# A two-layer graph kernel: scatters without staging, waits by groups of four chunks, and other shares of ScalarE

### What is the reference?

```python
# layer 1, on h = relu(layernorm(x)); twice: 4 heads of 64, then 1 head of 256
z = einsum('ni,hoi->nho', h, W1)
e = leaky(es[src] + ed[dst])                 # es, ed: z times a1
alpha = segment_softmax(e, dst)
m = segment_sum(alpha[:, :, None] * z[src], dst)
h1 = elu(m)
z2 = h1 @ W2.T                               # then the same softmax and sum, one head
x = x + out
# layer 2, on h = relu(layernorm(x)), normalized over the nodes
a_in  = segment_sum((h @ W_in + b_in)[src] * edge_weight, dst)
a_out = segment_sum((h @ W_out + b_out)[dst] * edge_weight_n2, src)
xi, hh = concat(a_in, a_out) @ W_x2i + b_x2i, h @ W_h2h
gate = sigmoid(i_i + h_i); new = tanh(i_n + h_n)
x = x + new + gate * (h - new)
```

### What does the change do?

- The scatters are written out one after another. They read `back_at` and `back_w` directly, with no staging, no loop and no wait for a free half.
- A third table, `lands`, holds for each item the number of the group of four chunks in which its chunk lies, plus one. In the second aggregation SyncE waits for each group of four chunks in order and counts it; TensorE waits before every fourth item for the count that `lands` gives for the fourth item on. Before, it waited at item n for chunk n's group.
- In the first aggregation ScalarE weighs all four heads, and VectorE copies the weights' five columns, in items of odd place; in the others ScalarE does two heads and the copy, and VectorE two heads, as before.
- The sums of the first aggregation are set to zero by GpSimd, after the rows' tables are written, and no longer by VectorE at the head of that stage.
- The first four loads of rows of the first softmax go out on ScalarE's queue.
- The stores of `h_tab` all go out on ScalarE's queue, in three pieces for each part; SyncE kept one of them before, ahead of its two loads of blocks.
- Small buffers share space with others.

```diff
+                c(v.tensor_scalar(slot[:], jcol[:], 0.25, -0.45, ALU.mult, ALU.add))
+                c(v.tensor_scalar(slot[:], slot[:], ROUND, ROUND - 1.0, ALU.add, ALU.subtract))
+                c(v.tensor_copy(four_i[:], slot[:]))
...
                 def load(n, b, r):
+                    if layer == 1 and isinstance(n, int) and n < WAYS:
+                        return
...
+            if layer == 1:
+                @block.scalar
+                def _(act):
+                    for n in range(WAYS):
+                        nc.scalar.dma_start(rows_l[:, n, :], rows_of(row_local, n)).then_inc(s_rows[n], 16)
+                        nc.scalar.dma_start(rows_o[:, n, :], rows_of(row_other, n)).then_inc(s_rows[n], 16)
...
-                    nc.scalar.activation(scaled[:, k % SEL, D:WA], w_all[...], ACT.Copy)
-                    for h in range(HH):
+                    if k % 2 == 0:
+                        nc.scalar.activation(scaled[:, k % SEL, D:WA], w_all[...], ACT.Copy)
+                    for h in range(HH if k % 2 == 0 else HEADS):
...
-                dve.wait_ge(table_read, 32)
-                nc.vector.memset(into, 0.0)
-                dve.drain().then_inc(s_zeroed, 1)
...
+                    if k % 2:
+                        nc.vector.tensor_copy(scaled[:, k % SEL, D:WA], w_all[...]).then_inc(s_scaled_dve, 1)
+                        return
...
+            @block.sync
+            def _(sp):
+                for n in range(0, EC, 4):
+                    sp.wait_ge(s_rows[n % R // 4], 64 * ((EC - 1 - n % R) // R + 1) + n // R * 64 + 64)
+                    sp.sem_inc(s_fours, 1)
...
+                    if k % 4 == 0:
+                        pe.wait_ge(s_fours, pe.value_load(it_d["lands"][0:1, bass.ds(n + 3, 1)], min_val=1, max_val=EC // 4))
                     at = places[0][k % 13] * (D + 1)
                     pe.wait_ge(s_sel, n + 1)
                     pe.wait_ge(s_added, n + 1)
-                    landed(pe, n, k, r, 64 * ((EC - 1 - k) // R + 1))
...
-                def half(g, r, h, first_use):
-                    if not first_use:
-                        pool.wait_ge(s_free[h], r * (16 * HALF_B) + first * 16 * HALF_B)
-                    at = (g * 2 + h) * HALF_B
-                    nc.gpsimd.tensor_copy(stage_bp[:, h, :], back_at[:, bass.ds(at, HALF_B)]).then_inc(s_stage, 1)
-                    nc.gpsimd.tensor_copy(stage_bw[:, h, :], back_w[:, bass.ds(at, HALF_B)]).then_inc(s_stage, 1)
-                    pool.wait_ge(s_stage, r * 4 + (2 * h + 2 + first * 4))
-                    pool.sem_inc(s_turn, 1)
-                    for k in range(HALF_B):
-                        nc.gpsimd.indirect_dma_start(back, bass.IndirectOffsetOnAxis(ap=stage_bp[:, h, k:k + 1], axis=0),
-                                                     stage_bw[:, h, k:k + 1], None).then_inc(s_free[h], 16)
...
+                for n in range(first, last):
+                    nc.gpsimd.indirect_dma_start(back, bass.IndirectOffsetOnAxis(ap=back_at[:, n:n + 1], axis=0),
+                                                 back_w[:, n:n + 1], None).then_inc(s_back, 16)
...
                 spread_rows(pool, ahead)
+                nc.gpsimd.memset(acc[0:TN, :], 0.0).then_inc(s_sums_clear, 1)
                 firsts_out(pool)
...
-                for i in range(PARTS):
-                    sp.wait_ge(s_n, 2 * PARTS + i + 1)
-                    store_part(sp, i, 0, 64)
                 sp.wait_ge(s_sent, 1)
...
-                    for lo, hi in ((64, 112), (112, TN)):
+                    for lo, hi in ((0, 64), (64, 112), (112, TN)):
                         store_part(nc.scalar, i, lo, hi)
```

More of the change, by code:

```diff
@@ L31 @@
 BP = EC // 4
-HALF_B = 28
 DUMP = NT * 128 * NB * TN
@@ L40 @@
 EPS = 1e-5
-assert EC % (2 * HALF_B) == 0 and EC % 8 == 0 and BP <= 128 and DUMP + EP < 1 << 24
+assert EC % 8 == 0 and BP <= 128 and DUMP + EP < 1 << 24
 assert R % SEL == 0 and SEL % 13 == 0 and NI % R == 0 and EC >= R
@@ L196, in build @@
         row_other = dram("row_other", (NI * CH,), BF16)
-        tile_tab, slot_tab = dram("tile_tab", (NI,), I32), dram("slot_tab", (NI,), I32)
+        tile_tab, slot_tab, land_tab = (dram(k, (NI,), I32) for k in ("tile_tab", "slot_tab", "land_tab"))
         edge_tab = dram("edge_tab", (2, IP))
@@ L225, in build @@
         back_w = sb("back_w", [128, EC])
-        stage_bp = sb("stage_bp", [128, 2, HALF_B], I32)
-        stage_bw = sb("stage_bw", [128, 2, HALF_B])
         first_i = sb("first_i", [128, NB - NT + 1], I32)
@@ L236, in build @@
         it_d["slots"] = sb("dst_slots", [1, NI], I32)
+        it_d["lands"] = sb("dst_lands", [1, NI], I32)
         chunk_ix = sb("chunk_ix", [128, EC], I32)
@@ L389, in items @@
         def items(block, scope, name, recs, counts, it):
-            t25 = [sb(f"{name}_b{i}", [128, NT], F32, scope) for i in range(8)]
+            t25 = [t[:, i * NT:(i + 1) * NT] for t in (incl, off) for i in range(4)]
             start, end, sc, ec, n, ib, dl, tmp = t25
@@ L399, in items @@
             slot_i = sb(name + "_slot_i", [IP, IQ], I32, scope)
+            four_i = sb(name + "_four_i", [IP, IQ], I32, scope)
             rows = rec_all[0:IP, :].rearrange("p (q n) -> p q n", q=IQ)
@@ L404, in items @@
             loc_b = place[0:IP, 0:IQ * CH // 2].bitcast(BF16).rearrange("p (q s) -> p q s", q=IQ)
-            lo_b = sb(name + "_lo_b", [IP, IQ, CH], BF16, scope)
+            lo_b = place_i[0:IP, 0:IQ * CH // 2].bitcast(BF16).rearrange("p (q s) -> p q s", q=IQ)
             prev = sb(name + "_prev", [IP, 2], F32, scope)
@@ L504, in spread_rows @@
                 pool.dma_start(slot_tab.rearrange("(p q) -> p q", q=IQ), slot_i[:]).then_inc(s_t, 16)
+                pool.dma_start(land_tab.rearrange("(p q) -> p q", q=IQ), four_i[:]).then_inc(s_t, 16)
                 pool.wait_ge(s_rw, 1)
@@ L511, in spread_rows @@
                 between(0)
-                pool.wait_ge(s_t, 32)
+                pool.wait_ge(s_t, 48)
                 pool.dma_start(it["tiles"][:], tile_tab.rearrange("(o n) -> o n", o=1)).then_inc(s_tl, 16)
                 pool.dma_start(it["slots"][:], slot_tab.rearrange("(o n) -> o n", o=1)).then_inc(s_tl, 16)
+                pool.dma_start(it["lands"][:], land_tab.rearrange("(o n) -> o n", o=1)).then_inc(s_tl, 16)
                 pool.wait_ge(s_ed, 32)
@@ L522, in _ @@
             def _(sp):
-                sp.wait_ge(s_tl, 64)
+                sp.wait_ge(s_tl, 80)
             def turn(pe):
@@ L733, in load @@
                     sp.dma_start(rows_o[:, b, :], rows_of(row_other, n)).then_inc(s_rows[b], 16)
-                staggered(sp, NG, ((load, 0),), ways=WAYS)
+                if layer > 1:
+                    staggered(sp, NG, ((load, 0),), ways=WAYS)
+                else:
+                    with sp.Fori(1, NG // WAYS) as i:
+                        for b in range(WAYS):
+                            load(i * WAYS + b, b, i)
+            if layer == 1:
[4 more added lines that the diff above has]
+                        nc.scalar.dma_start(rows_o[:, n, :], rows_of(row_other, n)).then_inc(s_rows[n], 16)
             @block.vector
@@ L935, in add_item, with aggregate_heads @@
             nc.vector.tensor_tensor(o, o, bank[k % 4][0:TN, 0:W], ALU.add).then_inc(s_added, 1)
-        def aggregate_heads(block, scope, name, table, matches, late, table_read):
-            s_scaled_act, s_scaled_dve, s_sel, s_product, s_added, s_zeroed, s_turn = (
-                sem(name + k) for k in ("_half", "_use", "_sel", "_mm", "_add", "_z", "_turn"))
+        def aggregate_heads(block, scope, name, table, matches, late, s_zeroed):
+            s_scaled_act, s_scaled_dve, s_sel, s_product, s_added, s_turn = (
+                sem(name + k) for k in ("_half", "_use", "_sel", "_mm", "_add", "_turn"))
             HH = HEADS // 2
@@ L962, in scale @@
                     act.wait_ge(s_product, n + 1)
-                    nc.scalar.activation(scaled[:, k % SEL, D:WA], w_all[:, bass.ds(n * (HEADS + 1), HEADS + 1)], ACT.Copy)
-                    for h in range(HH):
+                    if k % 2 == 0:
+                        nc.scalar.activation(scaled[:, k % SEL, D:WA], w_all[:, bass.ds(n * (HEADS + 1), HEADS + 1)], ACT.Copy)
+                    for h in range(HH if k % 2 == 0 else HEADS):
                         last = nc.scalar.activation(scaled[:, k % SEL, h * HID:(h + 1) * HID], ring_flat[:, bass.ds(at + h * HID, HID)],
@@ L986, in make @@
                     landed(dve, n, k, r)
+                    if k % 2:
+                        nc.vector.tensor_copy(scaled[:, k % SEL, D:WA], w_all[:, bass.ds(n * (HEADS + 1), HEADS + 1)]).then_inc(s_scaled_dve, 1)
+                        return
                     wv = w_all[:, bass.ds(n * (HEADS + 1) + HH, HEADS - HH)]
@@ L1030, in aggregate_one @@
         def aggregate_one(block, scope, name, table, W, before, stored):
```

(37 more changed lines are left out.)

### What did one profiled run look like?

The page is one execution under the profiler, slowest core; times in us unless marked ns, Lnnn a source line. Parts: engine busy times, 40 slices in busy tenths (PEclk is TensorE's granted clock), DMA queues, the critical chain, the costliest instruction groups (busy, mean ns, idle before and its releaser), DMA issues. The chain is left out here.

```text
span 2395.9 us, 38839 instructions
## 1 busy us (share of the span) xinstructions
PE 1646.1 (69%) x8812; PEld 1182.8 (49%) x8813; DVE 1519.9 (63%) x4441; ACT 412.6 (17%) x1747; POOL 1658.3 (69%) x1732
## 2 busy tenths in 40 slices
PE   4547763666666756464655555564599999999985
PEld 3326661343333334353443333343477877877852
DVE  5749987666666666587655555557555555555556
ACT  4200003554444454100000000002100000000013
POOL 3747777777777777777777777777476666666632
PEclk9655555778877778655777777777799999999999
DMA  8997850333333321595333333321555655556523
GB/s 341 320 378 158 160 99 17 94 100 101 100 102 102 102 80 29 150 229 144 105 105 105 106 106 106 105 85 45 158 195 178 202 168 198 187 174 202 167 90 121
DMA packets 135810, 342.26 MB, mean 143 GB/s; under 512 B 39040, under 2 KB 53470, under 8 KB 126897
## 3 DMA queue, kind: packets, MB, share of 16 engines
q1 hardware_dynamic: 60944, 172.61, 23.7%
q0 software_dynamic: 71664, 159.88, 23.0%
q10 hardware_dynamic: 3088, 8.56, 1.2%
HBM read 275.69 MB, written 65.22 MB: 142 GB/s over the span
## 5 line engine op out<-in xcount | busy, mean ns | idle before, releaser
L1700 POOL DMA_INDIRECT ring<-z_tab,chunk_ix x784 | 763.1, 973 | 243.4 <-issue 224.2
L1116 POOL DMA_INDIRECT ag_rowb<-h_tab,ag_ixb x416 | 400.8, 963 | 184.2 <-issue 114.8
L1486 POOL DMA_INDIRECT back<-stage_bw,stage_bp x392 | 404.8, 1033 | 133.1 <-issue 122.3
L935 DVE TENSOR_TENSOR acc<-acc,bank 125x261 f32 (+1 forms) x832 | 351.3, 422 | 146.9 <-PE bank L1083 140.2
L1083 PE MATMUL bank<-ring,ag_selb 128*125 x832 | 296.1, 515 | 206.1 <-DMA ring<-z_tab,chunk_ix 130.0
L1020 PE MATMUL bank<-ag_scl,ag_selb 128*125 128x261 f32 x832 | 300.9, 497 | 181.7 <-DVE acc L935 155.7
L2123 PE MATMUL bank<-hb,block_in 125*125 125x257 f32 (+2 forms) x1400 | 363.0, 380 | 19.6 <-DMA block_in<-back 19.6
L1083 PEld LDWEIGHTS bank<-ring,ag_selb 128*125 128x125 f32 x832 | 199.3, 254 | 302.9 <-issue 265.2
L1178 DVE TENSOR_TENSOR acc<-acc,bank 125x256 f32 x416 | 175.3, 421 | 230.2 <-PE bank L1211 229.1
L1020 PEld LDWEIGHTS bank<-ag_scl,ag_selb 128*125 128x125 f32 x832 | 176.2, 236 | 276.3 <-DVE ag_selb L984 181.0
L2123 PEld LDWEIGHTS bank<-hb,block_in 125*125 125x125 f32 (+2 forms) x1400 | 262.2, 187 | 63.3 <-DMA block_in<-back 20.5
(11 more groups left out here) (328 smaller groups left out, 1672.9 us busy)
## 6 DMA issues: line engine op xcount, KB each, us to landing
block_in<-back SPq DMA_DIRECT2D x25, 1750.0 KB, 9.6
back<-w_all SPq DMA_DIRECT2D x42, 1024.0 KB
es_shared<-row_local SPq DMA_DIRECT2D x104, 256.0 KB
es_shared<-row_other SPq DMA_DIRECT2D x104, 256.0 KB
ring<-z_tab,chunk_ix POOLq DMA_INDIRECT x784
ag_rowb<-h_tab,ag_ixb POOLq DMA_INDIRECT x416, 3.4
back<-stage_bw,stage_bp POOLq DMA_INDIRECT x392
gate_tab<-base_res SPq DMA_DIRECT2D x25, 250.0 KB
```

Source lines behind the costliest of these rows:

```text
L935: nc.vector.tensor_tensor(o, o, bank[k % 4][0:TN, 0:W], ALU.add).then_inc(s_added, 1)
L1116: nc.gpsimd.indirect_dma_start(rows[:, k % RB, 0:D], None, table, bass.IndirectOffsetOnAxis(ap=ix[:, k:k + 1], axis=0)).then_inc(s_rows[k ...
L1486: nc.gpsimd.indirect_dma_start(back, bass.IndirectOffsetOnAxis(ap=stage_bp[:, h, k:k + 1], axis=0), stage_bw[:, h, k:k + 1], None).then_in ...
L1700: nc.gpsimd.indirect_dma_start(ring[:, n % R, 0:D], None, table, bass.IndirectOffsetOnAxis(ap=chunk_ix[:, n:n + 1], axis=0)).then_inc(s_ro ...
```

### How fast was the old version?

| | us |
|---|---|
| median of the runs | 2402.15 |
| time of the profiled execution | 2397.64 |
| its span in the profile | 2395.9 |
| GpSimd busy | 1658.3 (69%) |
| TensorE busy | 1646.1 (69%) |
| VectorE busy | 1519.9 (63%) |
| ScalarE busy | 412.6 (17%) |
| 784 gathers into the ring, busy, and idle before them | 763.1 and 243.4 |
| 392 scatters into `back`, busy, and idle before them | 404.8 and 133.1 |
| mean granted clock of TensorE, as a share of full speed | 0.788 |

### What was predicted before the run?

GpSimd's indirect transfers were taken to set the time from about 175 to 1604 us. The sum was 2402 - 17 (scatters) - 4 (first aggregation) - 17 (second's end) + 1 (stores) + 4 (clears) = 2369 us, range 2352 to 2388.

### What happened to the run time?

The kernel now needs 1.5% less time.

The kernel after takes 2368.03 us (median of four runs, 2363.43 to 2371.09) against 2403.0 us (2401.11 to 2407.02) before, measured beside it: a ratio of 0.9847, 95% interval 0.9826 to 0.9868; by the medians it is 35 us less. The profiled execution was the slowest of the four, 2371.09 us, and that of before was one of the faster ones, so the two traces differ by only 26.6 us.

What follows compares the result with a forecast made beforehand.

Steps and rivals of the forecast that it cites:

- GpSimd's row of indirect transfers: From about 175 to 1604 us GpSimd issues one indirect transfer after another and everything else waits for rows.
- The scatters, forecast 17 us less: First two groups of scatters: written out, they save about 12 us at twelve halves and 5 us for two pauses.
- the price of a loop turn: In the groups of scatters, each loop turn shows one more pause, 2.77 us in the cited rows; two such, 5 us.
- The first aggregation, forecast 4 us less: GpSimd's waits for VectorE to free the ring: of 8.5 us some 4 go, by clearing sums elsewhere and shorter VectorE work.
- The end of the second aggregation, forecast 17 us less and all of it to count: After the second aggregation's last gather: exact waits leave about eight items, 6 us, so 17 us less, counted in full.
- the chain behind it, not the last scatters, ends that stage, so this counts in full: At the second aggregation's end: the chain behind the tail ends the stage, so all 17 us count.
- The clears were forecast 4 us later: Before the first scatter: the first rows' loads share the transfers of the clears, which GpSimd waits for, costing 4 us.
- The third piece of each store on ScalarE's queue, forecast 1 us: Stores of h: three for each part on ScalarE's queue cost 1 us.
- ScalarE had room for four heads: First aggregation's weighing: ScalarE has room for four heads; no time was added for it.
- The way to slower: Second aggregation: TensorE's register load costs 2.71 us, 104 of them add 50 us, tail's gain lost, about 2435 us; slower 0.05.

### Why was the prediction right in total and wrong in its terms?

The forecast was 2369 us, the measured time 2368.03 us. That it fits so closely is luck: one term was far too small, two were too large, and they cancel. The largest single cause of the gain isn't in the forecast at all: with half as many of VectorE's two-operand products beside them, the 360 gathers of the first aggregation take 960 ns of GpSimd each and no longer 1002 ns, 15.1 us in all.

Counted in the two profiled executions, the first aggregation gave 19.4 us, the two groups of scatters 12.2, and the second aggregation's end 5.9; 7.2 us were lost before the first scatter, 0.4 in the second aggregation's gathers and 3.3 in the last stages. That is 26.6 us, where the medians say 35, as the profiled execution of after was the slowest of its four.

**What bounds the kernel.** GpSimd's row of indirect transfers was said to set the time from 175 to 1604 us. That holds: what was taken from its chain moved the stages behind it, and in the second aggregation, where nothing changed for it, the 392 gathers' issues took 490.2 us before and 490.6 us after.

**The scatters, forecast 17 us less.** The mechanism was there, the size was not. In the traces the two groups shrank by 5.7 and 6.5 us. The staging copies and their wait are gone (about 1 us at each of 12 places), but the pause that was taken for the price of a loop turn isn't one: written out, the scatters still have one pause in each group, 4.95 and 6.20 us, where the loops had 3.87 and 2.77. In the traces of before, of after and of all six variants it stands before the 114th scatter of each group, with or without a loop; in the kernel before, the one turn that each group's loop makes, after 112 scatters, happens to lie next to it. What makes it was not tried. Of the second group's 6.5 us, 4.0 are in the scatters' own busy time (1013 ns each before, 989 after), which leaving out the staging doesn't explain: with the scatters alone written out it stayed at 1012 ns, and that group shrank by 2.9 us. And the gain isn't free-standing: with the scatters alone written out the kernel took 2398.42 us against 2400.86 (ratio 0.9992, 0.9982 to 1.0001). The gathers behind the first group then waited 7.77 and 3.80 us for a full ring, where before there was one wait of 3.79. In the kernel after, whose sums are cleared elsewhere so that the stage begins at 400 us rather than 404, neither wait is left. That it is the clearing which makes the scatters' gain count is read from these traces; it wasn't tried by itself.

**The first aggregation, forecast 4 us less.** This is the term of the sum that was most mis-sized, and the main cause of the outcome lies here. The forecast read only GpSimd's waits for the ring. The 360 gathers' stretch fell by 19.4 us, of which 15.1 us are shorter gathers: 1002 ns each before, 960 after. In the second aggregation the same instruction took 949 ns before, so the row to read was there (GpSimd's gathers in that stretch of the kernel before):

```profile
L1700 POOL DMA_INDIRECT ring<-z_tab,chunk_ix x392 | 372.1, 949 | 119.4 <-issue 111.8 <-PE bank L1083 7.6
```

With both engines weighing two heads in every item again, and all else of the change kept, a gather took 1004 ns and the kernel 2386.49 us: 18 of the 35 us given back by the medians, 21 when each kernel is set against the kernel before beside it. This is the largest single share. VectorE's weighing product reads the ring and the weights, two operands in SBUF, and where it falls on the start of a gather's issue the issue is longer. Timeline of VectorE and GpSimd in the kernel before, first without a product, then with one at the gather's start:

```profile
460.71 0.96 POOL L1700 DMA_INDIRECT ring<-z_tab,chunk_ix  x1 [0.30 <-issue]
460.76 0.42 DVE L935 TENSOR_TENSOR acc<-acc,bank 125x261 f32 x1
...
463.30 1.16 POOL L1700 DMA_INDIRECT ring<-z_tab,chunk_ix  x1 [0.30 <-issue]
463.36 0.28 DVE L988 TENSOR_TENSOR ag_scl<-ring,w_all 128x128 f32<-128x128 f32 x1
463.56 0.42 DVE L935 TENSOR_TENSOR acc<-acc,bank 125x261 f32 x1
463.89 0.28 DVE L984 TENSOR_SCALAR ag_selb<-col,dst_local 128x125 f32<-128x125 f32 x1
464.09 0.28 DVE L988 TENSOR_TENSOR ag_scl<-ring,w_all 128x128 f32<-128x128 f32 x1
```

The moment counts. In the kernel before, 146 of the 360 gathers have a product that starts within 0.2 us of their own start, and these take 1083 ns on average; the other 214 take 948 ns, and of these the 109 with a product only later beside them take 949. In the kernel after it is 61 gathers of 1022 ns, and 299 of 949. Over 948 ns that makes 19.7 us before and 4.5 us after, which is the whole gain in busy time. The additions into the sums have one operand in PSUM and run beside the gathers of the second aggregation too, at 949 ns. With a sum that reads one operand put into the odd items, as long and as often as the product that had been there, a gather took 971 ns and the kernel 2372.32 us. So it is mostly the kind of the operands and only to a quarter VectorE's load. The Trainium skill, page "SBUF — State Buffer", section "Who interferes with whom", says that "a DVE instruction with two SBUF inputs contends with a GpSimd instruction that reads SBUF", and that a reduction on this chip never does. By the first (a gather reads its row numbers, `chunk_ix`, from SBUF) the traces agree for a product at a gather's start, with 1083 against 948 ns, and not for one later in it, with 949 ns. By the second they agree to 9 ns: 77 gathers with only a sum beside them took 956 ns, those with neither 947.

**The end of the second aggregation, forecast 17 us less and all of it to count.** The tail itself shrank by 21.4 us, more than forecast. The step that failed is "the chain behind it, not the last scatters, ends that stage, so this counts in full". The slack between the two chains was not read from the trace and set against what the tail would give. Behind the last scatter come its landing, 8.2 us in the kernel after, and GpSimd's drain, 8.87 us, which the forecast didn't see because before it lay under the normalization. In the kernel after, ScalarE is ready at 1667.7 us and the stage ends at 1679.3, with GpSimd. With the old wait put back alone the aggregation ended 29.3 us after its last gather, 21.7 us later than in the kernel after. The next stage began 8.7 us later, and the kernel took 2377.42 us, 9 us more than with the whole change by the medians and 12 us when each is set against the kernel before beside it: about half of the tail counts. Against the kernel before it is less, 5.9 us in the traces, as there ScalarE's stores at the stage's end were shorter.

**The costs.** The clears were forecast 4 us later for sharing the transfers with the first rows; the scatters began 3.5 to 6 us later than with these loads back on SyncE's queue, so the term was about right at its place, though with the loads put back the kernel took 2367.29 us, no measurable difference. The third piece of each store on ScalarE's queue, forecast 1 us, lengthened the stores' issue there from 12.6 to 15.1 us; in the kernel after this stays hidden, since GpSimd ends the stage. With the old wait put back, where ScalarE ends it, the issue took 17.7 us, and the stretch from VectorE's first work on the normalization to the next stage 83.3 us against 79.8 in the kernel before. ScalarE had room for four heads, as forecast: its busy time rose from 412.6 to 488.7 us, and GpSimd never waited for it more than 0.3 us at the ring.

**The way to slower.** It needed a single register load on TensorE to cost the 2.71 us of a set of 13. TensorE makes 104 of them, and the second aggregation's gathers took 490.6 us against 490.2, so it didn't come about.

**What stays open.** What makes the pauses inside the scatters; why gathers with a product at their start took 1121 ns with a one-operand sum added and 1022 without; why the second group's scatters became shorter; and 3 us more in the last stages of the profiled execution of after, which lie within the spread of its runs.

### What carries over to other kernels?

When GpSimd's issue of transfers is the clock of a kernel, compare the mean of one such instruction between stages: a few per cent more in one of them point at what another engine does meanwhile, and 42 ns on 360 gathers were worth more here than all that GpSimd had waited for VectorE at the ring (15.1 against 8.5 us). Before a gain at the end of a stage is counted in full, write down when each engine is through there, with its drain: the gain counts only until the chain that was second to end becomes the last, here after less than half to about half of 21 us. And work taken out of a chain that feeds a ring may pay only if the ring's consumer starts earlier too: with the scatters alone, 6.2 of 8.4 us came back as longer gathers and waits. And a pause that stands next to a loop turn in one trace isn't shown to be the turn's price: here it stayed at the same scatter when the loop was gone.

### What did the runs show of the hardware that was not expected?

- The time of a gather's issue on GpSimd depends on what VectorE starts at that moment. With a product of two SBUF operands starting within 0.2 us of the gather's start it took 1083 ns on average in the kernel before; with such a product only later beside it, 949; with none, 948.
- GpSimd's drain at the end of the stage with the last scatters took 8873 ns in seven kernels alike, after its wait for the last scatter's landing, with or without the block loads under way; those of ScalarE and VectorE there took 2.90 and 1.53 us.
- Each group of 168 scatters on GpSimd has one pause of 2.8 to 6.4 us that no wait explains, before its 114th scatter in all eight kernels, in a loop and written out alike. The rows of 360 and 392 gathers have none.
- VectorE's updates of x, 25 in a row that each read two operands in SBUF, go with one scatter of 7.61 us that starts among them, before and after alike. Timeline of after:

```profile
1587.45 9.99 DVE L1934 SCALAR_TENSOR_TENSOR x_sb<-acc,spread,x_sb  x25 [0.39 <-DVE spread L1929]
...
1590.68 7.61 POOL L1503 DMA_INDIRECT back<-back_w,back_at  x1 [0.30 <-issue]
```
